# Second expert layer of a graph network: one list of tiles sorted by expert in place of two

## The edit

Both lists become one, sorted by expert alone, with 23 tiles: `(2 * 1280 + 4 * 127) // 128`. A node's two rows can then lie in neighbouring tiles, so each tile takes its base from `once`, which two DMAs fill with a copy of `x` at the start, and the base fetch of tile j waits until the sums of tile j - 1 have landed there. Every tile stores its sums in `once` and, one tile later, its normalized rows in `x_mid`; the later of a node's two rows overwrites the earlier one. The normalized rows get a buffer of their own (NORM, where BIASED was), and BIASED shares its place with AGN. In the edited loop all tiles run the statistics and the normalization; before, the tiles of the second list did.

```diff
-TR = (NP + 3 * (P - 1)) // P
-SLOTS = RANKS * TR
+SLOTS = (RANKS * NP + NE * (P - 1)) // P
...
-    AGN, AGT, OWT, BIASED = small[:, 0, :], ...
+    AGN, AGT, OWT, NORM = small[:, 0, :], ...
+    BIASED = AGN
...
-        for rank in range(RANKS):
-            body(rank * TR, 0, rank - 1 if rank else None)
-            body(rank * TR + 1, 1, rank)
-            with eng.Fori(1, TR // 2 - rank) as turn:
-                body(rank * TR + turn * 2, 0, rank)
-                body(rank * TR + turn * 2 + 1, 1, rank)
-        body(SLOTS - 2, 0, RANKS - 1)
-        body(SLOTS - 1, 1, RANKS - 1, True)
+        body(0, 0, False)
+        body(1, 1, True)
+        with eng.Fori(1, SLOTS // 2) as turn:
+            body(turn * 2, 0, True)
+            body(turn * 2 + 1, 1, True)
+        body(SLOTS - 1, 0, True, True)
...
+        sp.dma_start(dram["once"][0:N, :], dram["x"]).then_inc(x_copied, 16)
+        sp.dma_start(dram["once"][N:NP + 1, :], dram["x"][0:NP + 1 - N, :]).then_inc(x_copied, 16)
...
-            if j >= TR + 2 and j < TR + 2 + G:
-                t = j - TR - 2
+            if j >= NT + 2 and j < NT + 2 + G:
+                t = j - NT - 2
...
         def write(j):
             pool.wait_ge(row_ready, j + 1)
-            nc.gpsimd.indirect_dma_start(out=dram["once"] if j < TR else dram["x_mid"], out_offset=bass.IndirectOffsetOnAxis(ap=LIST[:, j, 2:3], axis=0),
-                                         in_=BASE[:, j % 2, :], in_offset=None).then_inc(row_stored[j % 2], 16)
+            nc.gpsimd.indirect_dma_start(out=dram["once"], out_offset=bass.IndirectOffsetOnAxis(ap=LIST[:, j, 2:3], axis=0),
+                                         in_=BASE[:, j % 2, :], in_offset=None).then_inc(row_stored, 16)
+
+        def write_normalized(j):
+            pool.wait_ge(norm_ready, j + 1)
+            if j > 0:
+                pool.wait_ge(norm_stored, 16 * j)
+            nc.gpsimd.indirect_dma_start(out=dram["x_mid"], out_offset=bass.IndirectOffsetOnAxis(ap=LIST[:, j, 2:3], axis=0),
+                                         in_=NORM, in_offset=None).then_inc(norm_stored, 16)
 
         def base(j):
-            if j > 1:
-                pool.wait_ge(row_stored[j % 2], 16 * (j // 2))
-            if j == TR:
-                pool.wait_ge(row_stored[1], 16 * (TR // 2))
-            fetch(BASE[:, j % 2, :], dram["x"] if j < TR else dram["once"], j, 0, base_loaded)
+            if j > 0:
+                pool.wait_ge(row_stored, 16 * j)
+            fetch(BASE[:, j % 2, :], dram["once"], j, 0, base_loaded)
...
             if j > 0:
+                if j > 1:
+                    write_normalized(j - 2)
                 write(j - 1)
                 base(j)
...
-        write(SLOTS - 1)
-        for stored in row_stored:
-            pool.wait_ge(stored, 16 * TR)
+        write_normalized(SLOTS - 2)
+        write_normalized(SLOTS - 1)
+        pool.wait_ge(row_stored, 16 * (SLOTS - 1))
+        pool.wait_ge(norm_stored, 16 * SLOTS)
...
-                nc.vector.scalar_tensor_tensor(row, BIASED, mine[:, 3:4].bitcast(F32), row, ALU.mult, ALU.add).then_inc(row_ready if rank == 0 else made, 1)
+                nc.vector.scalar_tensor_tensor(row, BIASED, mine[:, 3:4].bitcast(F32), row, ALU.mult, ALU.add).then_inc(row_ready, 1)
 
             def spread():
-                made_by(3)
+                dve.wait_ge(row_ready, j + 1)
...
             def normalized():
-                made_by(6)
-                nc.vector.tensor_scalar(row, row, MV[:, 0:1], RSTD[:, 0:1], ALU.subtract, ALU.mult).then_inc(row_ready, 1)
-
-            return [biased, above, added], [spread, mean, variance, inverse, normalized] if rank else []
+                made_by(5)
+                if not isinstance(j, int) or j > 0:
+                    dve.wait_ge(norm_stored, j * 16)
+                nc.vector.tensor_scalar(NORM, row, MV[:, 0:1], RSTD[:, 0:1], ALU.subtract, ALU.mult).then_inc(norm_ready, 1)
+
+            return [biased, above, added], [spread, mean, variance, inverse, normalized]
...
+            if before:
+                dve.wait_ge(row_ready, j)
             nc.vector.tensor_scalar(AGN, ps[:, 2, :], ...).then_inc(near_read, 1)
```

More of the change, by code:

```diff
@@ L107, in experts_stage @@
     small = keep["shared"][:, :].rearrange("p (n d) -> p n d", d=D)
-    AGN, AGT, OWT, BIASED = small[:, 0, :], small[:, 1, :].rearrange("p (k n) -> p k n", k=KT), small[:, 2, :].rearrange("p (k n) -> p k n", k=KT), small[:, 3, :]
+    AGN, AGT, OWT, NORM = small[:, 0, :], small[:, 1, :].rearrange("p (k n) -> p k n", k=KT), small[:, 2, :].rearrange("p (k n) -> p k n", k=KT), small[:, 3, :]
+    BIASED = AGN
     OWN, BASE = small[:, 4:6, :], small[:, 6:8, :]
@@ L144, in experts_stage @@
     CH = sb("CH", [P, RANKS, NE, NT])
-    CH16 = sb("CH16", [P, RANKS, NE, NT], BF16)
+    CH16 = sb("CH16", [P, NE, NT], BF16)
     SPREAD, PACKED = INVB[:, 0:NT * ET], INV[0:1, NT * ET // 2:]
     spare = AG1[:, 2 * D:]
-    PLACE, TOTAL = (spare[:, i * RANKS * NE * NT:(i + 1) * RANKS * NE * NT].rearrange("p (r e t) -> p r e t", r=RANKS, e=NE) for i in range(2))
-    RUN = spare[:, 2 * RANKS * NE * NT:2 * RANKS * NE * NT + RANKS * NE * (NT + 1)].rearrange("p (r e t) -> p r e t", r=RANKS, e=NE)
+    PLACE, TOTAL = (spare[:, i * NE * NT:(i + 1) * NE * NT].rearrange("p (e t) -> p e t", e=NE) for i in range(2))
+    RUN = spare[:, 2 * NE * NT:2 * NE * NT + NE * (NT + 1)].rearrange("p (e t) -> p e t", e=NE)
     spread = SPREAD[0:1, :].rearrange("p (w g k) -> p w g k", w=NT, k=G)
@@ L153, in experts_stage @@
     weight = PACKED[0:1, NT * NG:NT * NG + G]
-    OFF = sb("OFF", [P, RANKS, NE])
-    STEPS = sb("STEPS", [P, TR])
+    OFF = sb("OFF", [P, NE])
+    STEPS = sb("STEPS", [P, SLOTS])
     HROW = sb("HROW", [P, NE])
@@ L163, in experts_stage @@
     ENTRY = sb("ENTRY", [P, RANKS, NT, 8], I32)
-    SLOT = sb("SLOT", [1, RANKS, TR, NE])
+    SLOT = sb("SLOT", [1, SLOTS, NE])
     EXPERT = sb("EXPERT", [1, 2, SLOTS + 1], I32)
@@ L196, in experts_stage @@
     near_read, nearT_ps, nearT_read = sem("near_read"), sem("nearT_ps"), sem("nearT_read")
-    slot_ps, slot_read, row_ready, row_stored = sem("slot_ps"), keep["slot_read"], sem("row_ready"), [sem(f"row_stored{i}") for i in range(2)]
+    slot_ps, slot_read, row_ready, row_stored = sem("slot_ps"), keep["slot_read"], sem("row_ready"), sem("row_stored")
+    norm_ready, norm_stored, x_copied = sem("norm_ready"), sem("norm_stored"), sem("x_copied")
     slot_bias = [sem(f"slot_bias{i}") for i in range(2)]
@@ L279, in sync_program @@
                 sp.wait_ge(slot_read, j - 1)
-            if j >= TR + 2 and j < TR + 2 + G:
-                t = j - TR - 2
+            if j >= NT + 2 and j < NT + 2 + G:
+                t = j - NT - 2
                 sp.dma_start(keep["x2"][0:EP, t, :], dram["edge_attr"][t * EP:(t + 1) * EP, :]).then_inc(keep["x2_loaded"], 16)
             sp.dma_start(BB[:, j % 2, :], dram["bl"][bass.ds(e, 1), 1, :].rearrange("e d -> (e d)").partition_broadcast(P)).then_inc(slot_bias[j % 2], 16)
-        for loaded in slot_bias:
-            sp.wait_ge(loaded, 16 * TR)
+        for i, loaded in enumerate(slot_bias):
+            sp.wait_ge(loaded, 16 * ((SLOTS + 1 - i) // 2))
     def gpsimd_program(pool):
@@ L339, in gpsimd_program @@
             fetch(OWN[:, j, :], dram["hidden"], j, 1, own_loaded[j])
+        pool.wait_ge(x_copied, 32)
         base(0)
@@ L466, in slot @@
                 high_of_next(j, following, RING - 1)
-            if before == 1:
+            if before:
                 root(j - 1)
@@ L472, in root @@
         def root(j):
-            act.wait_ge(var_ready, j - TR + 1)
+            act.wait_ge(var_ready, j + 1)
             act.sem_inc(waited_a, 1)
@@ L575, in gates @@
             sel = RANK[:, :, :].rearrange("p t e -> p e t")
-            earlier = PLACE[:, 0, :, :]
+            earlier = PLACE
             nc.vector.memset(earlier[:, 0, :], 0.0)
@@ L583, in gates @@
             step(nc.vector.tensor_tensor(CH[:, 0, :, :], sel, CH[:, 1, :, :], ALU.subtract))
-            nc.vector.tensor_copy(CH16[:, :, :, :], CH[:, :, :, :]).then_inc(chosen_ready, 1)
+            nc.vector.tensor_copy(CH16[:, :, :], sel).then_inc(chosen_ready, 1)
         def lists():
-            for m in range(TR):
+            for m in range(SLOTS):
                 nc.vector.memset(STEPS[:, m:m + 1], float(m * P))
@@ L592, in lists @@
                 nc.vector.memset(HROW[:, e:e + 1], float(e * NP))
-            nc.vector.memset(RUN[:, :, :, 0:1], 0.0)
-            nc.vector.memset(OFF[:, :, 0:1], 0.0)
+            nc.vector.memset(RUN[:, :, 0:1], 0.0)
+            nc.vector.memset(OFF[:, 0:1], 0.0)
             nc.vector.memset(ENTRY[:, :, :, :], 0)
@@ L599, in lists @@
             dve.wait_ge(places_ps, 1)
[L600 to L603, removed]
+            flat = "p e t -> p (e t)"
+            n = NE * NT
+            nc.vector.tensor_copy(PLACE.rearrange(flat), ps[:, 3, 0:n])
```

(51 more changed lines are left out.)

## The program it belongs to

```python
gates = softmax(x @ gate_W + gate_b)
top_v, top_i = top_k(gates, 2)
def sage_conv(h, W_l, b_l, W_r):
    aggr = segment_sum(h[src], dst) * inv_deg
    return aggr @ W_l + b_l + h @ W_r
for e in range(4):                       # each expert, two layers
    h = x
    for l in range(2):
        h = relu(sage_conv(h, Wl[e, l], bl[e, l], Wr[e, l]))
out = sum over the two chosen experts of top_v * h_e
x = layernorm(x + out)                   # what the stage below leaves in x_mid
```

## Baseline

| | before |
|---|---|
| time, median of 3 runs | 1505.34 us (1503.49 to 1506.33) |
| the profiled execution, its own time | 1502.6 us |
| its span in the profile | 1500.9 us |
| mean granted TensorE clock | 0.977 |
| PE busy | 1402.6 us (93%) |
| DVE busy | 954.9 us (64%) |
| ACT busy | 540.3 us (36%) |
| POOL busy | 396.2 us (26%) |

### Its profile

One profiled execution on the slowest core, in us unless ns is written; L12 is line 12 of the kernel. 1 busy time (PEld: TensorE's weight loads), 2 busy tenths in 40 slices (PEclk: granted clock), 3 DMA queues, 4 the chain that ended last, 5 costly groups with the idle time before them and its releaser, 6 DMA issues.

```text
span 1500.9 us, 26747 instructions
## 1 busy us (share of the span) xinstructions
PE 1402.6 (93%) x5927; PEld 754.2 (50%) x5938; DVE 954.9 (64%) x2521; ACT 540.3 (36%) x1106; POOL 396.2 (26%) x331
## 2 busy tenths in 40 slices
PE   7999999999999899998999389999999999999990
PEld 4998775544444455565555134444444444444430
DVE  7999735422100466666777577777776767677777
ACT  3012002201000456565564422234243534544473
POOL 0000013000000134432222574553453334433300
PEclk9999999999999999999999699999999999999995
DMA  4000103353021434333443355454355445543501
GB/s 147 0 0 0 57 10 124 142 193 123 35 91 43 155 131 136 127 115 120 144 150 106 100 160 148 137 161 142 120 160 143 128 117 149 149 130 115 166 15 69
DMA packets 96795, 167.24 MB, mean 111 GB/s; under 512 B 36398, under 2 KB 36649, under 8 KB 96685
## 3 DMA queue, kind: packets, MB, share of 16 engines
q1 hardware_dynamic: 50877, 90.07, 17.7%
q0 software_dynamic: 45696, 75.84, 17.6%
q10 hardware_dynamic: 112, 0.20, 0.0%
HBM read 139.83 MB, written 26.07 MB: 111 GB/s over the span
## 4 chain that ended last, share of the span: by engine, by line
PE 83%; DMA 5%; ACT 3%; issue 3%; DVE 3%; POOL 2%; DVEq 1%; ACTq 0%; SPq 0%; POOLq 0%
PE ps L1527 36%; PE ps L952 18%; PE ps L1009 8%; PE ps L871 7%; PE ps L994 5%; PE ps L898 3%; DMA AROW<-counts,LIST 2%; DMA shared_kept<-in_edge_attr 2%; ACT SUM L1441 2%; PE ps L970 1%; PE ps L922 1%; DVE ROW L1274 1%; PE ps L872 1%; POOL shared_kept L314 1%; PE ps L1043 1%
## 5 line engine op out<-in xcount | busy, mean ns | idle before, releaser
L1527 PE MATMUL ps<-PR,S 125*128 125x512 f32 x1352 | 597.9, 601 | 29.8 <-ACTq L1369 23.0
L1527 PEld LDWEIGHTS ps<-PR,S 125*128 125x128 f32 x1352 | 248.5, 191 | 339.9 <-issue 339.9
L1203 DVE TENSOR_TENSOR PR<-X,X 125x256 f32 (+1 forms) x656 | 219.3, 410 | 81.9 <-PE ps L1528 75.2
L1203 DVE TENSOR_TENSOR PR<-X,shared_kept 125x256 f32 x640 | 218.8, 416 | 78.8 <-PE ps L1528 71.4
L1174 POOL DMA_INDIRECT X<-x_mid,IDX x152 | 246.6, 1622 | 57.9 <-issue 40.5
L743 DVE TENSOR_TENSOR RL<-H,RH 128x512 fp32r<-128x512 f32 x240 | 156.3, 684 | 91.2 <-ACT RH L421 80.0
L1009 PE MATMUL ps<-W,shared_kept 128*128 x384 | 183.5, 600 | 1.3 <-ACT shared_kept L440 1.1
L724 DVE TENSOR_TENSOR AG<-ps,BB 128x512 f32<-128x512 f32 x40 | 27.6, 691 | 198.6 <-PE ps L952 198.4
L952 PE MATMUL ps<-W,shared_kept 128*128 128x512 f32 x320 | 140.8, 593 | 0.0
L952 PE MATMUL ps<-W,XT 128*128 128x512 f32 x320 | 140.6, 592 | 0.0
L410 ACT ACTIVATE H<-AG 128x512 f32<-128x512 f32 x40 | 25.3, 633 | 262.7 <-DVE AG L724 262.7
(11 more groups left out here) (229 smaller groups left out, 1247.9 us busy)
## 6 DMA issues: line engine op xcount, KB each, us to landing
shared_kept<-in_edge_attr SPq DMA_DIRECT2D x10, 2000.0 KB
X<-in_edge_attr SPq DMA_DIRECT2D x9, 2000.0 KB
hidden<-H SPq DMA_DIRECT2D x40, 256.0 KB, 2.0
W<-in_Wl SPq DMA_DIRECT2D x8, 1024.0 KB, 7.0
W<-in_Wr SPq DMA_DIRECT2D x8, 1024.0 KB, 8.9
BB<-in_bl SPq DMA_DIRECT2D x28, 256.0 KB, 4.4
counts<-H SPq DMA_DIRECT2D x10, 640.0 KB, 2.9
ROW<-x_mid SPq DMA_DIRECT2D x1, 2560.0 KB, 9.8
```

What stands on the lines that cost most here:

```text
L1203: ins = nc.vector.tensor_tensor(PR[c % 2][0:EP, tiles, j * EXT:(j + 1) * EXT], X1[half][0:EP, tiles, bass.ds(off[j], EXT)], X2[half][0:EP, ...
L1527: nc.tensor.matmul(bank, onehot, PR[c % 2][0:EP, j, :], start=False, stop=True, skip_group_check=True)
```

## Measured

New time over old: 0.9859, so faster.

| | before | after |
|---|---|---|
| time, median | 1505.59 us (1503.49 to 1506.33) | 1483.88 us (1482.65 to 1485.90) |
| ratio, 95% interval | | 0.9859 (0.9842 to 0.9876) |
| the profiled execution, its own time | 1502.6 us | 1482.65 us |
| its span in the profile | 1500.9 us | 1480.9 us |
| PE busy | 1402.6 us (93%) | 1390.1 us (94%) |

What follows compares the result with a forecast made beforehand. The prediction took TensorE to set the stage's pace. Savings of 13.2 us for one tile, 8.0 us of queue excess and 1 us in the last tile sum to 22 us, giving 1484 us, range 1479 to 1493.

Steps and rivals of the forecast that it cites:

- The excess of the second list is GpSimd's queue: In the second list, counts are fetched late behind a store awaiting normalization; storing the sums earlier removes 8.0 us.
- One tile is 13.2 us: In this stage, paced by TensorE, removing one tile saves 13.2 us.
- The new wait fits, with little to spare: In each tile, waiting for the sums to land makes counts land at 11.8 of 13.24 us, still in time.
- The last tile returns about 1 us: In the last tile, the base row's fetch, 4.03 us on the chain, starts earlier and returns about 1 us.
- The copy of the input goes early, while the DMA engines are nearly idle: The copy of the input is made early, with the DMA engines nearly idle; no size was given.
- The way to slower: In every tile, store and counts landings stretch each other, adding 1.1 us, ending at 1509 us; chance of slower 0.03.

## Afterwards

### Why the prediction was right

The time was forecast at 1484 us (1479 to 1493) and measured at 1483.88 us.

**The main cause.** Two things made the kernel 21.7 us faster. One tile of 24 is gone, at 13.24 us of TensorE's time. And the ten measured tiles of the second list, which took 14.05 us on average because their requests for counts waited in GpSimd's queue behind a store that waited for the normalization, take 13.25 us now, since the sums are stored before the normalization: 8.0 us. Between marks at the same places the chain of the stage became 286.10 - 264.92 = 21.2 us shorter.

**"The excess of the second list is GpSimd's queue": right, and shown apart.** With the store and the base fetch moved one turn back in the queue of the old kernel, and nothing else changed, its second list ran at 13.24 us a tile and the kernel took 1496.09 us, ratio 0.9946 (0.9926 to 0.9965): 8.1 us, as forecast. The forecast took the excess as 0.80 us in each of ten tiles; in the trace 5.3 us of it fell on the first two, where the first normalization came late, TensorE idled for 3.75 us and then lost 1.6 us more at a granted clock of 0.56, and only 2.7 us on the other eight. The sum does not change by that. The reverse, the new kernel with the store of the sums put behind the normalization, took 1575.54 us, with TensorE waiting for counts in 20 tiles, 59.0 us in all. With this order of requests, the merged list would have been a loss without the early store.

**"One tile is 13.2 us": right.** With a 24th tile of padding the new kernel took 1494.33 us, ratio 0.9938 (0.9915 to 0.9961) against 0.9859: about 12 us, give or take 4. The trace has 13.24 us for that tile and 1.4 us less in a gap at the stage's last store, which the kernel with the extra tile does not have.

**"The new wait fits, with little to spare": right in the outcome, too tight in size.** The counts were forecast to be requested 6.7 us after the store and to land at 11.8 us of the 13.24 us a tile takes. They are requested 5.6 us after it (617.16 to 622.75 us), since the wait for the landing of the sums runs while the store is still being issued, a time that the forecast counted twice, and land a median 4.9 us later, at 10.5 us. So GpSimd's 53.3 us of waiting for the sums in 22 tiles cost nothing, and TensorE's waits for counts, 6.2 us before, are gone. The Trainium skill, "DMA: Bandwidth & Descriptors", section "Anatomy of one DMA — SWDGE (gpsimd) path", fits a DMA from GpSimd by about 2.0 us plus its bytes at 436 GB/s. For a store of 128 rows of 2 KB that gives 2.6 us by estimate, and the trace's median of 2.8 us for the sums agrees; the stores of the normalized rows, as large, took a median 4.0 us in the same trace, so the fit does not hold for every store here.

**"The last tile returns about 1 us": wrong.** The base row did come in time and normalization ended 1.2 us earlier, but the last store then started 1.68 us after it instead of 0.28 us. The new kernel with a tile more starts that store after 0.26 us, so neither the extra wait in front of it nor the order of the queue explains the gap; its cause was not found. That the forecast still met the median to 0.1 us is luck: 21.2 us in the tiles were forecast and measured, the profiled executions differ by 20.0 us, and by the ratio's interval the gain is 18.7 to 23.8 us.

**"The copy of the input goes early, while the DMA engines are nearly idle": early, but not idle, and at no cost.** The copy is issued at 13.5 us, and in the old kernel the DMA engines were busy for 0.51 of the stretch from 10 to 30 us; with the copy they are for 0.87. The second tile's last products still start at 527.64 us, against 527.77 us before.

**The way to slower did not come.** It needed 14.35 us a tile through stretched landings, an estimate for which the forecast gave no working. The landing of the sums stayed at 2.8 us and that of the counts went from 5.1 to 4.9 us, though the transfers rose from 39.8 MB (514 to 830 us) to 44.4 MB (514 to 820 us).

### What to carry to other kernels

In an engine that issues requests in order, a request that feeds the bottleneck must not stand behind one that waits for a computation; read the order of issue in the timeline, and what released each. When two lists run at different paces, the difference of their averages gives the whole price of what differs between them, but look at single tiles before calling it a price per tile: here two of ten had two thirds of it. Moving one request in the queue tells the order from the work. A wait added to an engine with room costs nothing as long as the request behind it still lands within the bottleneck's period; measure that slack, 2.7 us here, before filling it.

### What the runs showed of the hardware

Waiting cost more than its own time. With the store of the sums behind the normalization, TensorE idled for the counts in each turn. In the turn shown above it came back at a granted clock of 0.62 on average from 718.0 to 722.5 us, against 1.00 in the 3.5 us behind; a pair of products there took 1.81 us in place of 0.91 us, as in 15 of the 20 turns with a wait. Since the normalization depends on those steps, the loop became 1.33 us longer in such a turn, and the measured 17.3 us a tile were over the 15 to 16 us expected. The kernel before shows the same once: after a wait of 3.75 us its pair of products took 1.81 us too, at a granted clock of 0.56 from 701.0 to 704.5 us. The Trainium skill, "TensorE: Matmul & The Clock Gate", Part 1, has two levels of the clock, 1.2 and 2.4 GHz, the lower when the engine has been idle; the doubled durations in the trace agree.
